# Causal stage: three GpSimd operations that wait for the end of VectorE's split of the maxima

## The chip, the cores and the metric

The kernel runs on one core of one Trainium2 chip. The metric is the device time of one execution in microseconds. Engines: TensorE (PE in the profile; PEld its weight loads), VectorE (DVE), ScalarE (ACT), GpSimd (POOL) and SyncE (SP, which here only issues DMAs). Each engine works through its own queue in order; semaphores order them against each other.

## What is computed

A block of attention with a residual and a layer norm, then a routed feed-forward part with a residual and a layer norm, on `x` of 8 x 1024 x 256 in float32. The change lies in the first part, the causal attention with 16 heads of 16:

```python
xn = (x - mu) / jnp.sqrt(var + 1e-06) * ln_g + ln_b
qkv = xn @ w_qkv.T + b_qkv
scores = jnp.einsum('bhqd,bhkd->bhqk', q, k) * scale
scores = jnp.where(causal[None, None], scores, -jnp.inf)
probs = jax.nn.softmax(scores / TEMP, axis=-1)
gate = jnp.clip(jax.nn.sigmoid(xn @ w_ent.T + b_ent), 0.1, 2.0)
out = jnp.einsum('bhqk,bhkd->bhqd', probs * gate, v)
x = _layernorm(x + (out @ w_out.T + b_out) * 0.1)
```

Behind it, `x` is also multiplied with two routing tokens (`jnp.einsum('bnd,d->bn', x, routing_token)`), for which the first part prepares the sums.

## The kernel before

The causal stage is `causal_attention`. It runs over 16 units u = 2b + hg: batch b (0 to 7) and half hg of its heads (0 or 1, eight heads each). A unit has 96 beats n; each engine's program is written out beat by beat in a function `step(b, hg, mid)`, and the same beat number in two engines' programs means that they are meant to be at about the same place. In a beat TensorE makes one block of scores of the unit 32 beats ahead (`psS`, L884) and one transposed block of the present unit (`psT`, L893, with the mask L896), VectorE takes the row maxima of the first (L663, L666), ScalarE the exponentials of the second (L570). Both rings of PSUM banks hold three blocks: TensorE's score n needs VectorE's maximum n-3, its transposed score n needs ScalarE's exponential n-3. Every fourth pair of beats TensorE multiplies with the values (L865).

Work that is not of the inner loop is hung on beats by tables of slots (`PJ_SLOT`, `Y_SLOT`, `OT_SLOT` and so on). All that TensorE does at these slots goes through one PSUM bank, `psM`, so each task waits until the task before it has been taken out of the bank. The ones that matter here:

- **The split of the maxima.** The row maxima of half a unit (four heads) are brought into three bf16 parts by five small VectorE operations `maxima(uu, half, stage)`: two reductions (L618, L620), then three subtractions with both inputs in SBUF (L623, L625, L628). Each raises `m_chain` by one. Half 1 of unit u is done at beats 32, 33, 34 of unit u, half 0 of unit u+1 at beats 81, 82, 83. TensorE transposes the parts (L808, beats 37 and 87), VectorE copies them out (L634), SP stores them and loads them again as three rows of `qs` (L375, L378), which TensorE needs at beat 48, and at beat 0 of the next unit.
- **The projections of unit u+2**, four pieces k = 0 to 3 (L840). TensorE starts one at a slot of `PJ_SLOT` (hg 0: 23, 28, 33, 39; hg 1: 9, 15, 20, 26), ScalarE takes the bf16 high part (L539) and VectorE the remainder `rest` (L730) two beats later, ScalarE the middle part (L546) four later, GpSimd the low part `lo` (L479) five later. `rest` has two buffers, so VectorE's `rest` of piece k needs `lo` of piece k-2 (`need(v, pj_lo, e - 1)`). SP stores the parts at beats 35 and 45 (hg 0), 22 and 33 (hg 1) (L352, L353), and loads them stacked (L367, L369) from beat 48 on.
- **The epilogue of batch b-1**, in units with hg = 0: GpSimd adds the bias to the residual (`xres`, L452, beat 20), four pieces of the output projection follow (`Y_SLOT` 66, 71, 76, 81; L847), and for each piece, counted from its slot: VectorE sums at +2 (L745), statistics at +3 and +5 (L750, L755), GpSimd makes `rstd2` at +6 (L485, L487), VectorE normalizes at +7 (L775), GpSimd multiplies with the two tokens at +9 (`prod`, L495), ScalarE sums these up at +11 (`junk`, L562, four operations with an accumulator, ahead of its exponential of that beat), SP stores `xn` at +11 (L400).

Flags say which of these a unit has: `main` and `ahead` for the units 0 to 15, `epi` for hg 0 and b from 1 to 8, `proj` while u+2 is below 16.

Of the kernel before, what the change touches and what calls it, by code (L numbers as in the profile page):

```python
# [40 lines left out]
def need(eng, sem, value):  # L41

    if isinstance(value, int) and value <= 0:
        return
    eng.wait_ge(sem, value)
# [9 lines left out]
def causal_attention(nc, x, ln_g, ln_b, w_qkvT, b_qkv, w_ent, b_ent, w_outT, b_out, toks_in, stat_dram, part_dram, x1_dram, scol, ident):  # L55

    with ExitStack() as ctx:
# [6 lines left out]
        def sem(name):  # L64
            return ctx.enter_context(nc.semaphore(name))
# [113 lines left out]
        m_chain = sem("m_chain")  # L179
# [50 lines left out]
        def flags(b, hg, mid):  # L230
            u = 0 if mid else 2 * b + hg

            def ok(v, n):
                return mid or 0 <= v < n
            return dict(
                main=ok(u, UNITS), tail=ok(u - 1, UNITS), ahead=ok(u + 1, UNITS), proj=ok(u + 2, UNITS),
                pre=hg == 0 and ok(b + 1, B), epi=hg == 0 and ok(b - 1, B),
                vals=hg == 1 and ok(b + 1, B), norm=hg == 1 and ok(b + 2, B))
# [59 lines left out]
        def every_step(eng, step):  # L298

            for b, hg in ((-1, 0), (-1, 1), (0, 0), (0, 1), (1, 0), (1, 1)):  # L300
                step(b, hg, False)
            for b, hg in [(b, hg) for b in range(2, B) for hg in range(2)] + [(B, 0)]:
                step(b, hg, False)
# [106 lines left out]
        @block.gpsimd  # L410
        def _(pool):
            pool.memset(ident[:], 0.0).then_inc(consts, 1)
            pool.memset(ident_b[:], 0.0).then_inc(consts, 1)
            pool.memset(mask_qk[:], 0.0).then_inc(consts, 1)
            pool.memset(mask_kq[:], 0.0).then_inc(consts, 1)
            pool.memset(mhalf[:], -0.5).then_inc(consts, 1)
            pool.memset(eps_in[:], LN_EPS).then_inc(consts, 1)
            pool.memset(eps_out[:], OUT_EPS).then_inc(consts, 1)
            pool.wait_ge(consts, 7)
            for m in (ident, ident_b):  # L420
                pool.affine_select(out=m[:], in_=m[:], compare_op=ALU.not_equal, fill=1.0, base=0,
                                   pattern=[[-1, P]], channel_multiplier=1).then_inc(consts, 1)
            pool.affine_select(out=mask_qk[:, 512 - P:512], in_=mask_qk[:, 512 - P:512], compare_op=ALU.is_ge, fill=NEG, base=0,
                               pattern=[[-1, P]], channel_multiplier=1).then_inc(consts, 1)
            pool.affine_select(out=mask_kq[:], in_=mask_kq[:], compare_op=ALU.is_ge, fill=NEG, base=0,
                               pattern=[[1, P]], channel_multiplier=-1).then_inc(consts, 1)

            def deviations(e):

                need(pool, mv_done, NT * (e + 1))  # L430
                need(pool, xn_ready, NT * e)
                pool.tensor_tensor(rstd[:], mv[:, :, 1], eps_in[:], ALU.add).then_inc(rs_chain, 1)
                need(pool, rs_chain, e + 1)
                pool.tensor_tensor(rstd[:], rstd[:], mhalf[:], ALU.pow).then_inc(rstd_ready, 1)

            deviations(0)

            def step(b, hg, mid):
                f = flags(b, hg, mid)
                u = 2 * b + hg  # L440
                for n in range(BEATS):
                    if not mid and (b, hg, n) == (-1, 0, 46):
                        need(pool, pj_lo, 4)
                        for g in range(2):
                            need(pool, k_ones, g)
                            pool.memset(ks[g][QK_ROWS:QK_ROWS + PARTS, :, :], 1.0).then_inc(k_ones, 1)
                        need(pool, k_ones, 2)
                    if f["epi"] and n == 20:

                        need(pool, xr_in, 16 * b)  # L450
                        need(pool, bo_ok, 1)
                        pool.tensor_tensor(xres[:], xres[:], bo[:].unsqueeze(1).to_broadcast([P, NT, H]), ALU.add)\  # L452
                            .then_inc(xr_ok, 1)
                    if f["norm"] and n == STAT_SLOT + 13:
                        deviations(b + 2)
                    if f["vals"] and n == VX0_SLOT:

                        need(pool, v_gate, 3 * (b + 2))
                        need(pool, v_sum, 8 * (b + 1) + 4)
                        pool.tensor_tensor(vx[0][:, :, :, 0:HD], vx[0][:, :, :, 0:HD],  # L460
                                           gate[:, 3, :].unsqueeze(2).unsqueeze(3).to_broadcast([P, NT, HG, HD]),
                                           ALU.mult).then_inc(vx_ok[0], 1)
                    if f["main"] and hg == 0 and n == VX1_SLOT:

                        need(pool, v_sum, 8 * (b + 1))
                        need(pool, av, ITEMS * u)
                        pool.tensor_tensor(vx[1][:, :, :, 0:HD], vst[:].rearrange("p t (h d) -> p t h d", d=HD),
                                           gate[:, 3, :].unsqueeze(2).unsqueeze(3).to_broadcast([P, NT, HG, HD]),
                                           ALU.mult).then_inc(vx_ok[1], 1)
                    if f["proj"] and n - 5 in PJ_SLOT[hg]:  # L470

                        k = PJ_SLOT[hg].index(n - 5)
                        half, isk = divmod(k, 2)
                        e = 4 * (u + 2) + k
                        dst = kp if isk else qp
                        cols = slice(512 * half, 512 * half + 512)
                        need(pool, pj_mid, e + 1)
                        need(pool, pj_rest, e + 1)
                        pool.tensor_tensor(dst[:, 2, cols], rest[:, k % 2, :], dst[:, 1, cols], ALU.subtract).then_inc(pj_lo, 1)  # L479
                    if f["epi"] and n - 6 in Y_SLOT:  # L480
                        k = Y_SLOT.index(n - 6)
                        i = 4 * (b - 1) + k
                        t = slice(2 * k, 2 * k + 2)
                        need(pool, y_ag, 2 * i + 2)
                        pool.tensor_tensor(rstd2[:, t], mv2[:, t, 1], eps_out[:, t], ALU.add).then_inc(rs2_chain, 1)  # L485
                        need(pool, rs2_chain, i + 1)
                        pool.tensor_tensor(rstd2[:, t], rstd2[:, t], mhalf[:, t], ALU.pow).then_inc(rstd2_ready, 1)  # L487
                    if f["epi"] and n - 9 in Y_SLOT:

                        k = Y_SLOT.index(n - 9)  # L490
                        i = 4 * (b - 1) + k
                        need(pool, y_done, 2 * i + 2)
                        need(pool, s_dot, 2 * ROUTES * i if b < B else 2 * ROUTES * 4 * (B - 1) + 2 * k)
                        for route in range(ROUTES if b < B else 1):
                            pool.tensor_tensor(prod[:, route, :, :], xn[:, 2 * k:2 * k + 2, :],  # L495
                                               toks[:, route:route + 1, :].to_broadcast([P, 2, H]), ALU.mult).then_inc(s_prod, 1)

            every_step(pool, step)

        @block.scalar  # L500
# [1740 lines left out]
```

## Time and profile before

| | us |
|---|---|
| median of 3 runs | 2561.33 (2559.6 to 2568.53) |
| the profiled execution | 2560.69 |
| its span | 2559.0 |
| TensorE busy | 2332.1 (91%) |
| VectorE busy | 1833.1 (72%) |
| ScalarE busy | 1463.9 (57%) |
| GpSimd busy | 639.6 (25%) |

The causal stage fills roughly the first 1380 us of the span, a unit in its middle about 82. "Busy" is the share in which an engine has an instruction running; the page's 40 slices show TensorE at nine tenths in nearly all slices of the stage, and VectorE at seven to eight. In a timeline, a row gives start, duration, engine, line, operation, out<-in, the shape and a count of merged instructions, and in brackets the engine's idle time ahead of it with what ended it.

### The profile page before, as it was taken

The numbers are of one execution on the slowest core, as the hardware profiler recorded it, in microseconds if no ns is written. First come the engines' busy times: TensorE is split into PE (matmuls) and PEld (weight loads), VectorE is DVE, ScalarE is ACT, GpSimd is POOL, SyncE is SP. The second block draws the span as 40 slices with busy tenths as digits, with TensorE's granted clock in tenths as the row PEclk, the third lists the DMA queues.
The fourth block names the chain that finished last, engine by engine and source line by source line (L and its number), as shares of the span: only waits on it lengthen the run. The fifth ranks groups of instructions, "written<-read, shape, count | busy, mean of one in ns | idle before, by whom it ended". The sixth has DMA issues, their size and how long they took to land. (4 is left out here: it accounts for less than half of the span.)

```text
span 2559.0 us, 42696 instructions
## 1 busy us (share of the span) xinstructions
PE 2332.1 (91%) x14763; PEld 1289.3 (50%) x14763; DVE 1833.1 (72%) x5284; ACT 1463.9 (57%) x3272; POOL 639.6 (25%) x559
## 2 busy tenths in 40 slices
PE   5899999999989999999995999999999988999994
PEld 2444444444444444445432566666666654555552
DVE  3878778877878878787854667676767863577676
ACT  2366666656766666666672466666664223565552
POOL 4101211202212112121122122222221135355513
PEclk8899999999999999999997999999999997999997
DMA  7543553526444353434214000000000003333323
GB/s 131 104 76 53 104 85 72 87 48 109 77 71 86 58 109 68 67 78 67 44 35 124 17 9 17 9 17 9 11 15 9 1 12 107 85 85 88 93 55 91
DMA packets 138565, 159.17 MB, mean 62 GB/s; under 512 B 23218, under 2 KB 108637, under 8 KB 138256
## 3 DMA queue, kind: packets, MB, share of 16 engines
q1 hardware_dynamic: 128560, 140.09, 27.5%
q0 software_dynamic: 9216, 14.78, 3.1%
q8 instruction: 119, 1.95, 0.3%
q10 hardware_dynamic: 576, 1.57, 0.2%
q14 instruction: 94, 0.77, 0.1%
HBM read 105.18 MB, written 61.74 MB: 65 GB/s over the span
## 5 line engine op out<-in xcount | busy, mean ns | idle before, releaser
L570 ACT ACTIVATE pf<-psT 128x512 f32<-128x512 f32 (+3 forms) x1536 | 671.5, 496 | 378.5 <-PE psT L896 285.6
L663 DVE CUSTOM_DVE_ANT_0 psS<-psS,mask_qk 128x128 f32<-128x128 f32 (+3 forms) x1024 | 495.1, 499 | 202.8 <-PE psS L884 200.1
L884 PE MATMUL psS<-ks,qs 96*128 96x512 bf16 (+3 forms) x1536 | 507.5, 335 | 36.7 <-DVE m L663 20.6
L893 PE MATMUL psT<-qs,ks 99*128 99x512 bf16 (+3 forms) x1536 | 492.1, 329 | 12.6 <-ACT pf L570 11.1
L666 DVE TENSOR_REDUCE m<-psS 128x1 f32<-128x512 f32 x512 | 350.4, 684 | 43.6 <-PE psS L884 40.6
L865 PE MATMUL psO<-pf,vx 128*32 128x512 f32 (+3 forms) x3072 | 293.3, 500 | 0.0
L884 PEld LDWEIGHTS psS<-ks,qs 96*128 96x128 bf16 x1536 | 151.0, 98 | 272.2 <-issue 95.7
L1433 POOL TENSOR_TENSOR l_pn<-l_pr,l_rs 128x1024 f32<-128x1024 f32 x64 | 121.4, 1897 | 547.7 <-DVE l_rs L1662 547.7
L896 PE MATMUL psT<-mask_kq,ident_b 128*128 128x128 bf16 x1024 | 223.5, 220 | 0.0
L893 PEld LDWEIGHTS psT<-qs,ks 99*128 99x128 bf16 x1536 | 150.7, 98 | 121.2 <-ACT pf L570 74.1
L1400 POOL DMA_INDIRECT chosen_scratch<-h_xb,rowT x128 | 128.6, 1005 | 120.9 <-DVE h_xb L1838 75.2
L865 PEld LDWEIGHTS psO<-pf,vx 128*32 128x32 f32 x3072 | 80.7, 110 | 134.7 <-issue 76.7
L663 DVE DVE_READ_ACCUMULATOR2_ANT m<- 128x1 f32 x1024 | 144.0, 141 | 0.0
L840 PE MATMUL psM<-xnT,wqk 128*128 128x512 f32 x244 | 133.3, 633 | 11.3 <-DVE rest L730 11.3
L1854 DVE TENSOR_REDUCE h_nm<-h_psS 128x1 f32<-128x512 f32 x128 | 82.3, 684 | 75.7 <-PE h_psS L2113 75.7
L1507 ACT ACTIVATE l_pT<-l_psP 128x512 f32<-128x512 f32 x128 | 69.5, 595 | 114.8 <-PE l_psP L2002 113.0
L896 PEld LDWEIGHTS psT<-mask_kq,ident_b 128*128 128x128 bf16 x1024 | 101.1, 99 | 61.5 <-issue 1.4
L2045 PE MATMUL l_psYZ<-l_wo,l_aT 128*128 128x256 f32 x512 | 124.6, 387 | 4.7 <-DVE l_aT L1795 4.2
L1650 DVE TENSOR_REDUCE l_nmax<-l_psS 128x8 f32<-128x1024 f32 x64 | 78.3, 1223 | 65.7 <-PE l_psS L1969 65.7
L1957 PE MATMUL l_psX<-l_xhT,l_wkv 128*128 128x512 f32 x256 | 123.1, 605 | 0.0
L1957 PE MATMUL l_psX<-l_xhT,l_wq 128*128 128x512 f32 x256 | 120.7, 606 | 2.5 <-DVE l_xhT L1646 2.5
L1957 PE MATMUL l_psX<-l_wkv,l_xhT 128*128 128x512 f32 x256 | 121.8, 599 | 0.0
(281 smaller groups left out, 4060.8 us busy)
## 6 DMA issues: line engine op xcount, KB each, us to landing
qs<-part_scratch SPq DMA_DIRECT2D x192, 128.0 KB, 6.2
ks<-part_scratch SPq DMA_DIRECT2D x192, 128.0 KB, 6.8
part_scratch<-qp SPq DMA_DIRECT2D x32, 384.0 KB, 2.6
part_scratch<-kp SPq DMA_DIRECT2D x32, 384.0 KB, 3.4
xin<-in_L_attn_x_dram SPq DMA_DIRECT2D x8, 1024.0 KB, 13.0
xres<-in_L_attn_x_dram SPq DMA_DIRECT2D x8, 1024.0 KB, 15.6
x_scratch<-xn SPq DMA_DIRECT2D x32, 256.0 KB, 2.1
l_xu<-x_scratch SPq DMA_DIRECT2D x16, 512.0 KB, 3.9
```

What stands on the lines that cost most here:

```text
L570: act.activation(pf[:, m % RING, h, 0:w], psT[:, n % 3, 0:w], ACT.Exp, scale=SCALE).then_inc(ex, 1)
L663: v.tensor_tensor_reduce(out=psS[:, ns % 3, 0:w], in0=psS[:, ns % 3, 0:w], in1=mask_qk[:, 512 - w:512], scale=1.0, scalar=-3e38, op0=ALU.a ...
L666: v.tensor_reduce(m2[:, i, j, c:c + 1], psS[:, ns % 3, 0:w], AX.X, ALU.max).then_inc(mx, 1)
L840: last = pe.matmul(to, wqk[:, part, col:col + P], xnT[:, part, 512 * half:512 * half + 512], start=part == 0, stop=part == 1)
L865: last = pe.matmul(psO[VP * h:VP * h + VP, a - 512 * c:512], vx[g][:, j, 4 * qd + h, :], pf[:, pm % RING, h, 0:w], start=j == 0, stop=j == ...
L884: pe.matmul(psS[:, ns % 3, 0:w], qs[g1][0:QK_ROWS, i, P * j:P * j + P], ks[g1][0:QK_ROWS, i, a:a + w], start=True, stop=True).then_inc(sc, 1)
L893: last = pe.matmul(psT[:, n % 3, 0:w], ks[hg][:, i, P * j:P * j + P], qs[hg][:, i, a:a + w], start=True, stop=not diag)
L896: last = pe.matmul(psT[:, n % 3, 0:P], ident_b[:], mask_kq[:], start=False, stop=True)
L1400: pool.indirect_dma_start(out=chosen[b][:, :], out_offset=bass.IndirectOffsetOnAxis(ap=rowT[:, at:at + 1], axis=0), in_=xb[b % 2][:, c, :] ...
L1433: pool.tensor_tensor(pn[:], l_pr[:], l_rs[:, 1, :].unsqueeze(2).to_broadcast([P, FH, P]), ALU.mult).then_inc(s_n, 1)
L1957: last = pe.matmul(out, lhs, rhs, start=kt == 0, stop=kt == KT - 1)
L2045: last = pe.matmul(psY, l_aT[:, ft, :], lw_o[:, ft, :], start=ft == 0, stop=ft == FT - 1)
```

## The change

Three of GpSimd's operations get one more wait, on the semaphore of the split of the maxima. `m_chain` reaches 5 (2u + 2) when half 1 of unit u is split (VectorE's beat 34), and 5 (2u + 3) when half 0 of unit u+1 is (beat 83). No instruction is added, taken out or moved in any queue.

- The bias on `xres` at beat 20 waits for half 1 of the same unit (units 2, 4, ..., 14).
- `lo` of piece k = 3, at beat 31 of units with hg = 1, waits for half 1 of the same unit (units 1, 3, ..., 13).
- The products `prod` of piece k = 1, at beat 80, wait for half 0 of the next unit (units 2, 4, ..., 14).

```diff
@@ -449,6 +449,8 @@
 
                         need(pool, xr_in, 16 * b)
                         need(pool, bo_ok, 1)
+                        if f["main"]:
+                            need(pool, m_chain, 5 * (2 * u + 2))
                         pool.tensor_tensor(xres[:], xres[:], bo[:].unsqueeze(1).to_broadcast([P, NT, H]), ALU.add)\
                             .then_inc(xr_ok, 1)
                     if f["norm"] and n == STAT_SLOT + 13:
@@ -476,6 +478,8 @@
                         cols = slice(512 * half, 512 * half + 512)
                         need(pool, pj_mid, e + 1)
                         need(pool, pj_rest, e + 1)
+                        if f["main"] and hg == 1 and k == 3:
+                            need(pool, m_chain, 5 * (2 * u + 2))
                         pool.tensor_tensor(dst[:, 2, cols], rest[:, k % 2, :], dst[:, 1, cols], ALU.subtract).then_inc(pj_lo, 1)
                     if f["epi"] and n - 6 in Y_SLOT:
                         k = Y_SLOT.index(n - 6)
@@ -490,6 +494,8 @@
                         k = Y_SLOT.index(n - 9)
                         i = 4 * (b - 1) + k
                         need(pool, y_done, 2 * i + 2)
+                        if f["ahead"] and k == 1:
+                            need(pool, m_chain, 5 * (2 * u + 3))
                         need(pool, s_dot, 2 * ROUTES * i if b < B else 2 * ROUTES * 4 * (B - 1) + 2 * k)
                         for route in range(ROUTES if b < B else 1):
                             pool.tensor_tensor(prod[:, route, :, :], xn[:, 2 * k:2 * k + 2, :],
```

## Rows read from the trace of the kernel before

**Rows 1.** Busy time by stretch, unit 4: stretch, length, busy us (instructions), clock, DMA
```profile
411.00:493.00 82.00, 76.18 (x547) 39.57 (x546) 66.22 (x219) 57.96 (x148) 24.56 (x22) 1.00 0.51 98
```

The columns of rows 1 are PE, PEld, DVE, ACT, POOL, granted clock, DMA share and GB/s.

**Rows 2.** Waits, 248 to 1299 us: waiter <- releaser: us in total, times, longest
```profile
PE psM L808 <- DVE rest L730: 6.4, 6, 1.4
```

**Rows 3.** Timeline of unit 4, beats 28 to 37
```profile
432.73 4.54 POOL L452 TENSOR_TENSOR xres<-xres,bo 128x2048 f32<-128x2048 f32 x1 [15.83 <-DMA xres<-in_L_attn_x_dram]
...
436.64 0.68 DVE L623 TENSOR_TENSOR mr<-mn,mp 128x32 f32<-128x32 f32 x1
...
437.22 1.16 POOL L479 TENSOR_TENSOR qp<-rest,qp 128x512 bf16<-128x512 f32 x1
437.25 1.19 DVE L625 TENSOR_TENSOR mp<-mn,mp 128x32 bf16<-128x32 f32 x1
...
438.83 0.71 DVE L628 TENSOR_TENSOR mp<-mr,mp 128x32 bf16<-128x32 f32 x1
...
440.08 0.74 DVE L730 SCALAR_TENSOR_TENSOR rest<-psM,bqk,qp 128x512 f32<-128x512 f32 x1
...
440.87 0.26 PE L808 MATMUL psM<-ident_b,mp 128*96 128x128 bf16 x1 [1.31 <-DVE rest L730]
```

**Rows 4.** Timeline, the same place in unit 2 and in unit 12
```profile
274.60 1.42 DVE L623 TENSOR_TENSOR mr<-mn,mp 128x32 f32<-128x32 f32 x1
...
278.77 0.74 DVE L730 SCALAR_TENSOR_TENSOR rest<-psM,bqk,qp 128x512 f32<-128x512 f32 x1
...
1091.21 1.15 DVE L623 TENSOR_TENSOR mr<-mn,mp 128x32 f32<-128x32 f32 x1
...
1093.80 0.75 DVE L730 SCALAR_TENSOR_TENSOR rest<-psM,bqk,qp 128x512 f32<-128x512 f32 x1
```

**Rows 5.** Timeline, the same place in unit 14
```profile
1244.76 2.86 DVE L623 TENSOR_TENSOR mr<-mn,mp 128x32 f32<-128x32 f32 x1
...
1248.31 0.23 PE L884 MATMUL psS<-ks,qs 96*128 96x128 bf16 x1 [2.65 <-DVE m L663]
```

**Rows 6.** Timeline of unit 4, beats 79 to 92
```profile
477.61 2.53 POOL L495 TENSOR_TENSOR prod<-xn,toks 128x512 f32<-128x512 f32 x2 [1.21 <-DVE xn L775]
...
480.17 0.42 ACT L562 ACTIVATE junk<-prod 128x256 bf16<-128x256 f32 x1 [0.53 <-POOL prod L495]
...
480.36 0.71 POOL L487 TENSOR_TENSOR rstd<-rstd,mhalf 128x2 f32<-128x2 f32 x1
...
481.83 0.18 DVE L628 TENSOR_TENSOR mp<-mr,mp 128x32 bf16<-128x32 f32 x1
...
482.41 0.34 PE L893 MATMUL psT<-qs,ks 99*128 99x384 bf16 x1 [0.46 <-ACT pf L570]
...
482.53 0.72 DVE L775 TENSOR_SCALAR xn<-xn,mv,rstd 128x256 f32<-128x256 f32 x2
...
485.91 0.42 ACT L562 ACTIVATE junk<-prod 128x256 bf16<-128x256 f32 x1 [1.94 <-POOL prod L495]
...
489.80 0.66 PE L822 MATMUL psM<-ident,oT 128*128 128x128 f32 x4 [0.85 <-DVE AO L652]
```

**Rows 7.** Timeline of unit 3, beats 30 to 48
```profile
355.98 1.16 POOL L479 TENSOR_TENSOR kp<-rest,kp 128x512 bf16<-128x512 f32 x1 [2.90 <-ACT kp L546]
...
358.74 0.12 DVE L623 TENSOR_TENSOR mr<-mn,mp 128x32 f32<-128x32 f32 x1
...
364.55 0.27 SPq L378 DMA_DIRECT2D qs<-max_scratch  x1
...
370.19 0.38 PE L884 MATMUL psS<-ks,qs 96*128 96x512 bf16 x1
```

**Rows 8.** Timeline of unit 7's end, where TensorE waits for the reloaded maxima
```profile
737.90 0.25 SPq L378 DMA_DIRECT2D qs<-max_scratch  x1
...
740.25 0.39 PE L884 MATMUL psS<-ks,qs 96*128 96x512 bf16 x1 [1.29 <-DMA qs<-max_scratch]
```

**Rows 9.** The page's DMA issues: KB each, median us from issue to landing
```profile
part_scratch<-kp SPq DMA_DIRECT2D x32, 384.0 KB, 3.4
```

## The prediction

> **What bounds the kernel now.** The diff touches GpSimd alone, and only in the causal stage, so I read that stage first by its units (front: a unit is half of the heads of one batch, 96 beats). In unit 4 TensorE is busy 76.18 us of 82, VectorE 66.22, ScalarE 57.96, GpSimd 24.56 [rows 1]. No engine is full: TensorE's queue is in order, three scores and three transposed scores can be in flight, and each engine in turn holds it up. So a short stall of VectorE or ScalarE may vanish in these buffers, and one over some two or three beats (a beat is about 0.85 us here) goes into the time. The list of waits tells where that already happens on a path that a new wait touches: TensorE waits 6.4 us in 6 places, at the transposes of the maxima, for VectorE's `rest` [rows 2]. Then I read the timeline at the two splits of the maxima of a unit, half 1 at beats 32 to 34 and half 0 of the next unit at beats 81 to 83.
>
> **What the change can give.** At beats 32 to 34 of an even unit, VectorE's three small subtractions run beside GpSimd's work on SBUF. Their usual time is 0.18 us each; in unit 4 they take 0.68, 1.19 and 0.71, and they end within 0.06 us of the end of a GpSimd operation: L623 ends at 437.32 where `xres` ends at 437.27, L625 at 438.44 where the first `lo` part ends at 438.38 [rows 3]; the second `lo` part follows and L628 meets it. They are held up until the GpSimd operation is through. This costs VectorE 2.04 us in that unit (2.58 less three times 0.18). The Trainium skill states the same for two inputs from SBUF ("SBUF — State Buffer", section "Who interferes with whom"), and by that rule alone the change would be a gain; it is the second rival below. At the other two places nothing is held up before: in unit 3 the last `lo` part ends at 357.14 and L623, at 358.74, takes 0.12 us [rows 7]; at beat 81 of unit 4 the products of `k == 1` end at 480.14, and L628 takes 0.18 [rows 6].
>
> **First wait, the bias on `xres` (beat 20, units 2, 4, ..., 14).** GpSimd's queue is in order. Behind the waiting instruction stand the `lo` parts k = 0 and k = 1 (beats 28 and 33). VectorE's `rest` of k = 2 (beat 35) needs the `lo` of k = 0, because it writes over the buffer that this one reads, and TensorE's transposes of the maxima (beat 37) need that `rest`: they share the bank, and TensorE idles 1.31 us for it already (440.87) [rows 3]. So the new wait puts a long operation in front of something that is late. In numbers, for unit 4: without the hold-ups L623 to L628 would end 1.17 us after L623 starts (TensorE's score of beat 34 is there at about 0.5, its maximum takes 0.47, L628 0.18, by the trace's own durations). Then `xres`, 4.49 us from start to start (432.73 to 437.22), then `lo` k = 0, 1.16, then two hand-overs of about 0.07. `rest` k = 2 starts 6.97 us after L623: 436.64 + 6.97 = 443.61 in place of 440.08, that is 3.53 late [rows 3]. In the same way unit 2 gives 274.60 + 6.97 - 278.77 = 2.80, the least, and unit 12 gives 1091.21 + 6.97 - 1093.80 = 4.38, the most [rows 4]; units 6, 8 and 10 lie between (3.04, 4.05, 3.76). Sum of six: 21.6 us. The gain from the hold-ups is already in it. Nothing hides it: TensorE stands at beat 37 in either kernel, and once `rest` is there everything runs as before, only later. (By GpSimd's spans in place of start to start, 4.54 for 4.49, it would be 0.3 us more in all. The Trainium skill, "Perfetto Trace Analysis", section "GPSIMD Engine Instruction", says to trust the spacing of starts rather than spans; here the two differ by 1% and it makes no odds.)
>
> Unit 14 has no projections left, so nothing queues behind `xres`. There L623 takes 2.86 us and TensorE then idles 2.65 us for VectorE's maximum [rows 5]. That goes away: -2.6 us. `xres` itself is needed only at beat 68.
>
> Two DMA effects of the first wait. SP sends the parts at beat 35 when `lo` k = 1 is done, about 1.5 us later against the rest than now, so just ahead of the store of the maxima. Such a part lands after 3.4 us in the median [rows 9]; if the small store waits for it, its reload starts up to 2.5 us later. In unit 3 (same distance of beats) the reload is issued at 364.55 and TensorE needs it at 370.19, 5.64 us on [rows 7]; where TensorE did wait for a reload it came 2.35 us after its issue (737.90, 740.25) [rows 8]. Cover 3.3 us: price 0, at most 1 us a unit.
>
> **Second wait, `lo` k = 3 of an odd unit (beat 31; units 1, 3, ..., 13).** It moves from 355.98 to the end of L628, in unit 3 358.74 + 1.17 = 359.9 [rows 7], nearly 4 us. Nobody on an engine needs it before beat 30 of the next unit; behind it in GpSimd's queue is the gate on `vx` at beat 66. Only SP waits: its two stores of parts go to about 361.1 to 362, a little ahead of the store of the maxima, whose reload has the same cover as above, again 0 with 1 us a unit as a bound. It gives nothing either, as L623 there was not held up.
>
> **Third wait, products of k = 1 (beat 80, units 2, 4, ..., 14).** They start at 477.61 now and would start after L628, 482.01, plus some 0.07: 4.5 us later. ScalarE adds them up (`junk`) at beat 82, ahead of the exponentials of beat 82; it starts that at 480.17, the moment the products are ready, its exponentials follow, and TensorE's beat 85 waits for the first of these (482.41, idle 0.46) [rows 6]. There is no slack at all in this chain, so it is late by the whole 4.5. Also behind the waiting instruction is `rstd2` of k = 2, and VectorE stops at beat 83 for it: 482.08 + 2.53 for the products + 0.93 (from their end at 480.14 to that of `rstd2` at 481.07 now) = 485.5 in place of 482.53, 3.0 late, inside ScalarE's 4.5 [rows 6]. Can it be made up? The products of k = 2 are 3.0 late too, so ScalarE's next sum, ahead of which it idles 1.94 (485.91), is only 3.0 late [rows 6]. But TensorE's own chain from beat 85 (values, transposes of the maxima, copy, the output transposes at 489.80, where it waits for VectorE [rows 6]) keeps the 4.5 except for some 0.2 where VectorE waits now. So I take 4.3, with 3.0 as the lower end: 7 x 4.3 = 30.1 (21 to 31.5).
>
> **Sum.** 21.6 - 2.6 + 30.1 = 49.1 us. The profiled execution takes 2560.69 us (0.64 under the median of the runs, no difference), so 2560.7 + 49.1 = 2609.8, say 2610. The later stages have no changed line and shift as a whole.
>
> **Rivals.**
> (a) Only one of the two costs stays: ScalarE and TensorE take back most of the third wait in the next unit's start (ScalarE is busy only 58 of 82 us [rows 1]), so that 1 to 2 us of it remain per unit: 2561 + 19 + 7 x 1.5 = about 2590. Against it: both are bound by each other's order, and free time of ScalarE is waiting for TensorE. Chance 0.13.
> (b) Faster: the hold-ups go and what GpSimd does later is hidden. This has one condition, that `lo` k = 0 comes before VectorE's `rest` of k = 2 would have to wait for it. Then the 6.4 us of TensorE's idling at the transposes [rows 2] and unit 14's 2.65 [rows 5] go: 2552, and 2548 if the rest of VectorE's held-up time counts as well. It turns at `xres` plus `lo` taking about 3 us (in unit 2 from 274.60 + 1.17 to `rest` at 278.77 [rows 4]), where they take 5.65. By the Trainium skill's rule named above this is what the edit would bring. Chance 0.03.
> (c) The stores of parts that now meet the store of the maxima delay the reload past its cover, in odd and even units: 14 x 1 to 2 us on top, 2624 to 2638. For it: the collision is new. Against: cover 3.3. Chance 0.10.
> (d) The costs of first and third wait are mostly absorbed by the three-deep buffers, and what is left cancels against the gain: within 0.5%, 2550 to 2573. Against: both stalls are over three beats long and start where TensorE is idle already. Chance 0.04.
> The forecast itself, 2600 to 2620: 0.70.
>
> **How the numbers follow.** Range: forecast, rival (a) and the lower half of (c) hold about 0.88, so from 2590 to 2624 leaves some 0.2 out on both sides together. About 0.5% (13 us) is what a measurement of this kernel can tell from no change. Faster by more than that: below 2548, only the far end of (b), 0.02. Within: (d) and the rest of (b), 0.05. Slower: 0.93.
>
> **What would show it.** In the profile after: L623, L625, L628 all near 0.18 us at beats 32 to 34 of even units, also where they were long; `xres` starting right after L628; `rest` k = 2 idle some 4 us before it, put down to GpSimd's `lo`; TensorE's L808 in units 2 to 12 idle for about 5 us in place of 1.31; ScalarE idle about 5 us ahead of `junk` of k = 1 in place of 0.53; even units 7 to 8 us longer, odd ones as before, unit 14 about 2 us longer. It is wrong if even units grow by under 4 us, if VectorE's small subtractions stay long (then something else held them), or if TensorE shows waits for the reload of the maxima.

## The result, and the profile after

| | before | changed |
|---|---|---|
| median of six runs, us | 2561.35 | 2632.45 (2631.36 to 2633.78) |
| span of the profiled execution, us | 2559.0 | 2630.9 |

The ratio is 1.0274, 95% interval 1.0259 to 1.0289: slower by 71 us, where 49 were forecast, and outside the range (2590 to 2624).

The timeline of unit 4 of the changed kernel, at the place of [rows 3] (start, duration, engine, line, operation, out<-in, shapes, count; lines have moved by 2 to 6, so L629, L631, L634 are the three subtractions, L454 is `xres`, L483 `lo`, L736 `rest`, L814 the transposes of the maxima, L871 the product with the values):

```profile
449.19 0.18 DVE L629 TENSOR_TENSOR mr<-mn,mp 128x32 f32<-128x32 f32 x1
449.30 0.18 DVE L631 TENSOR_TENSOR mp<-mn,mp 128x32 bf16<-128x32 f32 x1
...
450.24 0.19 DVE L634 TENSOR_TENSOR mp<-mr,mp 128x32 bf16<-128x32 f32 x1
...
450.59 4.50 POOL L454 TENSOR_TENSOR xres<-xres,bo 128x2048 f32<-128x2048 f32 x1 [21.14 <-DVE mp L634]
...
455.05 1.15 POOL L483 TENSOR_TENSOR qp<-rest,qp 128x512 bf16<-128x512 f32 x1
...
456.29 0.75 DVE L736 SCALAR_TENSOR_TENSOR rest<-psM,bqk,qp 128x512 f32<-128x512 f32 x1 [4.37 <-issue]
...
457.10 0.34 PE L814 MATMUL psM<-ident_b,mp 128*96 128x128 bf16 x1 [4.97 <-DVE rest L736]
457.23 0.63 PE L890 MATMUL psS<-ks,qs 96*128 96x512 bf16 x1
...
458.22 3.64 PE L871 MATMUL psO<-pf,vx 128*32 128x512 f32 x16
```

The three subtractions are free of hold-ups, `xres` starts behind the third, `lo` of k = 0 behind `xres`, and `rest` of k = 2 when that one is done, 7.10 us after the first subtraction starts (6.97 forecast). TensorE idles 4.97 us in place of 1.31 [rows 3]. Then comes what the forecast lacks: its score block takes 0.63 us and its 16 products with the values 3.64. In the kernel before, at the same place of unit 4:

```profile
440.97 0.38 PE L884 MATMUL psS<-ks,qs 96*128 96x512 bf16 x1
...
441.50 1.92 PE L865 MATMUL psO<-pf,vx 128*32 128x512 f32 x16
```

Busy time by stretch of the changed kernel points to why (stretch, length, then PE, PEld, DVE, ACT, POOL busy with their counts, the granted share of TensorE's clock, DMA share, GB/s). The first three rows are around the stall at beat 37 of unit 4, the last two around the one at beat 85:

```profile
451.00:456.00 5.00, 1.12 (x9) 0.53 (x7) 0.76 (x2) 1.50 (x3) 5.00 (x2) 1.00 0.00 0
456.00:463.00 7.00, 5.90 (x24) 1.86 (x25) 2.92 (x8) 1.84 (x4) 2.47 (x3) 0.51 0.36 119
463.00:471.00 8.00, 7.08 (x51) 3.27 (x49) 5.19 (x17) 3.71 (x12) 1.16 (x1) 1.00 0.20 69
500.00:506.00 6.00, 1.03 (x8) 0.54 (x7) 2.85 (x8) 2.37 (x10) 3.87 (x5) 0.82 0.00 0
506.00:511.00 5.00, 5.00 (x23) 1.19 (x22) 1.67 (x8) 3.25 (x12) 2.83 (x4) 0.53 0.16 52
```

TensorE was idle for most of 451 to 456 (busy 1.12 of 5 us). From 456 to 463 it is granted 0.51 of its clock, that is the lower level, 1.2 GHz in place of 2.4, and it is busy for 5.90 of the 7 us, at half speed; from 463 on the clock is 1.00 again. The same stands behind the stall at beat 85. The Trainium skill, "TensorE: Matmul & The Clock Gate", section "HAM oscillation — how this bites in real kernels", describes this for a kernel that waits for data between pieces of work; the rows above agree.

The place of [rows 6], unit 4 of the changed kernel (L501 the products, L568 ScalarE's sums, L781 VectorE's normalization, L899 the transposed score of beat 85):

```profile
500.77 0.19 DVE L634 TENSOR_TENSOR mp<-mr,mp 128x32 bf16<-128x32 f32 x1
...
501.10 2.50 POOL L501 TENSOR_TENSOR prod<-xn,toks 128x512 f32<-128x512 f32 x2 [5.74 <-DVE mp L634]
...
503.63 0.42 ACT L568 ACTIVATE junk<-prod 128x256 bf16<-128x256 f32 x1 [5.04 <-POOL prod L501]
...
504.56 0.73 DVE L781 TENSOR_SCALAR xn<-xn,mv,rstd 128x256 f32<-128x256 f32 x2 [3.00 <-POOL rstd L491]
...
505.87 0.50 PE L899 MATMUL psT<-qs,ks 99*128 99x384 bf16 x1 [4.97 <-ACT pf L576]
...
507.26 3.60 PE L871 MATMUL psO<-pf,vx 128*32 128x512 f32 x16
...
511.14 0.22 PE L814 MATMUL psM<-ident_b,mp 128*96 128x128 bf16 x1
```

TensorE idles 4.97 us in place of 0.46, which is the 4.5 forecast, and VectorE 3.00 (3.0 forecast). From the transposed score of beat 85 to the transposes of the maxima it then needs 511.14 - 505.87 = 5.27 us, in the kernel before 3.00.

Set out over the units, from the starts of the transposed scores of beats 0, 48 and 85 and of the transposes of the maxima in both traces, after minus before, in us:

| part | forecast | measured |
|---|---|---|
| first wait, beat 0 to the transposes at beat 37, units 2 to 12 | +21.6 | +22.4 |
| first wait, unit 14 | -2.6 | -2.7 |
| third wait, stall at beat 85 (+31.4) and what is made up behind it (-1.6) | +30.1 | +29.8 |
| TensorE slower from the transposes to beat 48, units 2 to 12 | 0 | +12.8 |
| TensorE slower from beat 85 to the transposes, units 2 to 14 | 0 | +15.1 |
| odd units | 0 | -4.9 |
| sum | +49.1 | +72.5 (spans: 71.9) |

The +12.8 is the difference to a kernel that itself loses 1.6 us to a low clock at this place in unit 6; against the 10.63 us of its other units it is 14.4.

The odd units have no place where the forecast has work for the change, and they gain: the kernel before has five short stretches in units 2 to 13 in which the clock is down, four of them in units 5, 7, 9 and 11, where the changed kernel has one. One, in unit 5 of the kernel before:

```profile
558.00:563.00 5.00, 3.46 (x25) 2.23 (x23) 4.82 (x22) 3.15 (x6) 0.00 (x0) 1.00 0.00 0
564.00:568.00 4.00, 4.00 (x21) 0.77 (x19) 1.50 (x6) 0.93 (x2) 0.00 (x0) 0.57 0.02 4
```

That unit is 1.7 us longer (80.9 against 79.2) than it is in the changed kernel, without the low stretch. These come and go from run to run at such places; behind the 4.97 us stalls the low clock is in all 13 places of the changed kernel.

### The profile page after: what moved, and what is told of

It is laid out like the page before. It is cut to its first block and busy times, and to the rows that moved or that the text cites. A ratio compares the mean times of both kernels' runs of the same rounds, so it can differ in the third digit from the quotient of the medians.

```text
span 2630.9 us, 42696 instructions
## 1 busy us (share of the span) xinstructions
PE 2352.5 (89%) x14763; PEld 1293.8 (49%) x14763; DVE 1821.5 (69%) x5284; ACT 1467.6 (56%) x3272; POOL 638.8 (24%) x559
## 5 line engine op out<-in xcount | busy, mean ns | idle before, releaser
L899 PE MATMUL psT<-qs,ks 99*128 99x512 bf16 (+3 forms) x1536 | 496.2, 331 | 41.3 <-ACT pf L576 39.7
L871 PE MATMUL psO<-pf,vx 128*32 128x512 f32 (+3 forms) x3072 | 308.3, 521 | 0.0
L899 PEld LDWEIGHTS psT<-qs,ks 99*128 99x128 bf16 x1536 | 151.2, 99 | 145.5 <-ACT pf L576 97.5
L871 PEld LDWEIGHTS psO<-pf,vx 128*32 128x32 f32 x3072 | 82.4, 112 | 144.2 <-issue 79.2
```

The costliest lines, as they stand in the source:

```text
L871: last = pe.matmul(psO[VP * h:VP * h + VP, a - 512 * c:512], vx[g][:, j, 4 * qd + h, :], pf[:, pm % RING, h, 0:w], start=j == 0, stop=j == ...
L899: last = pe.matmul(psT[:, n % 3, 0:w], ks[hg][:, i, P * j:P * j + P], qs[hg][:, i, a:a + w], start=True, stop=not diag)
```

## The experiments

All medians are set against the kernel before as it was measured beside each run (2560.6 to 2561.9).

**The three waits one by one.** Each run keeps one of the three added waits.

> Only the first wait (xres, units 2, 4, ..., 14). In the changed kernel TensorE idles 4.97 us at beat 37 of unit 4 and then its granted clock reads 0.50 to 0.52 from 456 to 463 us, where the kernel before reads 1.00. Theory A (stall plus the clock that falls after it): the whole growth of the first halves of the even units comes with this wait alone, 5.9 + 6.4 + 4.3 + 6.2 + 5.5 + 6.9 for units 2 to 12 and -2.6 for unit 14, +32.6 us, about 2594, with the clock at 0.5 behind each of six stalls. Theory B (the extra comes from stores of parts that meet the store of the maxima, or from the waits acting together): +19 us as predicted, 2580, and the rest shows up in the other runs.

> Only the second wait (lo of k = 3, odd units). Theory A: 0, within 1 us of 2561, since nobody but SP needs it before the next unit. Theory B (the stores of parts that meet the store of the maxima delay its reload): odd units 1 to 3 us longer, +7 to +20 us, with TensorE waiting for the reload at beat 48.

> Only the third wait (products of k = 1, units 2, 4, ..., 14). Theory A (stall plus low clock): the growth of the second halves alone, 6.6 + 6.6 + 6.3 + 6.1 + 6.0 + 6.3 + 6.9 = +44.8 us, about 2606, clock near 0.5 after the wait at beat 85. Theory B: only the predicted +30, 2591.

| wait | median, us | ratio, 95% interval | what the profile shows |
|---|---|---|---|
| first | 2588.32 | 1.0116 (1.0091 to 1.0141) | idle 4.97 at beat 37 of all six units; from there to beat 48 12.4 to 12.9 us, before 10.63 |
| second | 2559.33 | 0.9991 (0.9976 to 1.0006) | no new stall |
| third | 2602.87 | 1.0171 (1.0147 to 1.0195) | idle 4.97 at beat 85 of all seven; from there to the transposes 4.4 to 5.6 us, before 3.00 |

Above the kernel before, 27.0, -2.0 and 41.5 make 66.5 of the 71 us. The missing 4.6 lie within the intervals of the three, so the waits act alone as far as can be measured, and a cost of their meeting is not shown. Theory A's sizes hold within 3 to 6 us, those of theory B (19 and 30) do not. For the second wait, the stores of parts did move right ahead of the store of the maxima. The first row is this store in unit 3 of the kernel before, the others are from unit 3 of the changed kernel:

```profile
362.05 0.34 SPq L375 DMA_DIRECT2D max_scratch<-mt  x1
...
374.18 0.49 SPq L353 DMA_DIRECT2D part_scratch<-kp  x1
...
374.77 0.60 SPq L375 DMA_DIRECT2D max_scratch<-mt  x1
...
379.04 0.27 SPq L378 DMA_DIRECT2D qs<-max_scratch  x1
...
382.40 0.39 PE L890 MATMUL psS<-ks,qs 96*128 96x512 bf16 x1
```

From the store to the reload it takes 4.27 us (379.04 - 374.77) in place of 2.50 (364.55 [rows 7] - 362.05), and the reload is 3.4 us ahead of its use, where 2.35 are needed [rows 8]. So rival (c) had its collision, and about 1 us of cover was left in this unit.

**Is it the clock, or work that piled up?** In the run with the first wait alone TensorE gets something to do while it waits:

```diff
+                    if f["main"] and f["proj"] and f["epi"] and n == M1_SLOT:
+                        need(pe, ex, BEATS * u + n + 2 - 3)
+                        for _ in range(20):
+                            pe.matmul(psT[:, (n + 1) % 3, :], ident_b[:], mask_qk[:], start=True, stop=True)
                     if n in todo:
                         misc(n, 0)
```

> The first wait alone, and TensorE does 20 extra matmuls (128x512 bf16, results never read) at beat 37 ahead of the transposes of the maxima, so that it is busy for some 4.4 us of the 4.97 it idles there. Theory A (the 2.2 us that each stall costs beyond its length come from the clock that falls because TensorE is idle): the clock stays at 1.00, the stretch from the transposes to beat 48 is 10.6 us again in place of 12.4 to 12.9, and the time falls by 6 x 2.2 = 13 us from 2588 to about 2575. Theory B (the stretch is slower for another reason, such as work that piled up behind the stall): it stays at 12.4 to 12.9 and the time at 2588.

2572.47 us, ratio 1.0046 (1.0029 to 1.0062), 15.9 us less than without the extra matmuls. The timeline of unit 4, then its busy time by stretch:

```profile
444.15 4.26 PE L907 MATMUL psT<-mask_qk,ident_b 128*128 128x512 bf16 x19 [0.28 <-ACT pf L572]
...
448.86 0.26 PE L810 MATMUL psM<-ident_b,mp 128*96 128x128 bf16 x1 [0.45 <-DVE rest L732]
...
449.49 1.92 PE L867 MATMUL psO<-pf,vx 128*32 128x512 f32 x16
```

```profile
443.00:448.00 5.00, 4.72 (x26) 2.28 (x26) 0.66 (x2) 1.25 (x3) 5.00 (x3) 1.00 0.00 0
448.00:455.00 7.00, 6.55 (x41) 2.67 (x40) 4.20 (x12) 3.16 (x8) 2.25 (x2) 1.00 0.37 121
```

The wait is as long as before, the 16 products take 1.92 us again, and the stretch to beat 48 is 10.63 us in all six units. The extra matmuls are the only thing that was added, so the 1.8 to 2.3 us by which this stretch was longer are the clock's, and the clock follows TensorE's idling. (The stretches give 12.9 us of the 15.9; the rest is the changing low stretches elsewhere and the scatter of the runs.) The same for the whole change, with 20 more extra matmuls at beat 85 (into the score bank that comes next):

```diff
+                    if f["epi"] and f["ahead"] and n == 85:
+                        need(pe, mx, BEATS * us + ns + 2 - 3)
+                        for _ in range(20):
+                            pe.matmul(psS[:, (ns + 1) % 3, :], ident_b[:], mask_qk[:], start=True, stop=True)
```

> All three waits, and 20 extra matmuls of TensorE at beat 37 (units 2 to 12) and at beat 85 (units 2 to 14), so that the clock has no long idle stretch. By theory A, what is left is the sum that I predicted, 21.6 - 2.6 + 30.1 = 49, less what the kernel before itself loses to the clock (five places of 1.6 us, about -8): 2602 to 2611, in place of 2632, with the stretches behind both stalls as long as in the kernel before (10.63 and 3.00 us). If the clock explains the first place only: about 2618 or more, with 4.4 to 5.6 us from beat 85 to the transposes.

2603.74 us, ratio 1.0175 (1.0154 to 1.0196): 28.7 us of the change's cost are gone with all three waits still in place, and the distance from beat 85 to the transposes is 3.01 us in all seven units, that from the transposes at beat 37 to beat 48 10.63 in all six. The even units 2 to 14 are then 48.0 us longer than in the kernel before, or 49.7 without the 1.6 us that this one loses in its unit 6: the forecast's 49.1, once the clock is held. Unit 4 of this run:

```profile
493.72 4.49 PE L895 MATMUL psS<-mask_qk,ident_b 128*128 128x512 bf16 x20
493.85 2.51 POOL L501 TENSOR_TENSOR prod<-xn,toks 128x512 f32<-128x512 f32 x2 [5.75 <-DVE mp L634]
...
498.63 0.34 PE L903 MATMUL psT<-qs,ks 99*128 99x384 bf16 x1 [0.42 <-ACT pf L576]
...
501.64 0.22 PE L814 MATMUL psM<-ident_b,mp 128*96 128x128 bf16 x1
```

**Does a shorter stall keep the clock?** The third wait alone, for an earlier count:

```diff
-                            need(pool, m_chain, 5 * (2 * u + 3))
+                            need(pool, m_chain, 5 * (2 * u + 2) + 2)
```

> The third wait alone, but only for the two reductions at beat 81, which end 2.2 us before L628. The stall at beat 85 should be 2.7 us in place of 4.97. If the clock falls only behind the long stall (unit 14 of the kernel before idles 2.65 us and keeps 1.00), the cost is 2.25 - 0.25 = 2.0 us a unit, +14, about 2575, clock 1.00. If every stall lowers the clock in proportion: 41.5 x 2.25 / 4.5 = +21, 2582.

2584.28 us, ratio 1.0089 (1.0072 to 1.0106): 22 us, near the second figure, but not in proportion to anything. The stall itself is as long as it should be, 2.75 to 2.81 us, but the clock behind it is down in six of the seven units; units 4 and 6, around beat 85:

```profile
489.62 0.34 PE L895 MATMUL psT<-qs,ks 99*128 99x384 bf16 x1 [2.81 <-ACT pf L572]
...
655.51 0.34 PE L895 MATMUL psT<-qs,ks 99*128 99x384 bf16 x1 [2.79 <-ACT pf L572]
```

```profile
484.00:489.50 5.50, 2.82 (x17) 1.68 (x15) 5.50 (x20) 2.62 (x12) 3.46 (x5) 1.00 0.02 6
489.50:494.00 4.50, 4.38 (x22) 1.01 (x23) 2.09 (x9) 3.39 (x13) 3.31 (x4) 0.62 0.17 58
650.00:655.00 5.00, 2.72 (x16) 1.62 (x14) 5.00 (x17) 2.13 (x10) 3.40 (x4) 1.00 0.02 4
655.00:659.50 4.50, 3.94 (x31) 1.52 (x31) 3.48 (x13) 3.68 (x13) 3.38 (x4) 1.00 0.17 58
```

The same stall, TensorE without a gap ahead of it in both, and once 0.62, once 1.00. The stalls add 16.2 us in this profile (2.3 each), of which 0.6 are made up behind them, and the low clock 10.9 us more from beat 85 to the transposes, summed over the seven; the odd units are 3.1 us shorter than in the kernel before. So a stall of 2.8 us is dangerous, not safe.

My reason for the first figure, unit 14 of the kernel before, which keeps its clock behind 2.65 us [rows 5], was one draw. Four of the other runs leave the first half of unit 14 as it was: the ones with the second wait alone, with the third alone, with the third for the earlier count, and the next one. TensorE idles 2.43 to 2.78 us at this place, and the clock falls in all four. In the run with the second wait alone:

```profile
1249.26 0.23 PE L886 MATMUL psS<-ks,qs 96*128 96x128 bf16 x1 [2.78 <-DVE m L665]
```

```profile
1249.00:1253.00 4.00, 3.64 (x19) 1.21 (x23) 2.43 (x10) 0.98 (x2) 0.00 (x0) 0.57 0.03 6
```

**Who ends the stall at beat 85?** The third wait alone, with the products of k = 1 moved behind `rstd2` of k = 2 in GpSimd's queue:

```diff
-                    if f["epi"] and n - 9 in Y_SLOT:
+                    if f["epi"] and n in (Y_SLOT[0] + 9, Y_SLOT[1] + 11, Y_SLOT[2] + 9, Y_SLOT[3] + 9):
 
-                        k = Y_SLOT.index(n - 9)
+                        k = (Y_SLOT[0] + 9, Y_SLOT[1] + 11, Y_SLOT[2] + 9, Y_SLOT[3] + 9).index(n)
```

> The third wait alone, with rstd2 of k = 2 put ahead of the products of k = 1 in GpSimd's queue, so that VectorE's normalization at beat 83 no longer stands behind them. If ScalarE's sum of the products ends the stall, as I predicted (4.5 us against VectorE's 3.0), nothing changes: about 2603, TensorE idle 4.97 at beat 85. If VectorE's stop is part of it: up to 3 us a unit less, 2582 to 2595.

2606.07 us, ratio 1.0170 (1.0153 to 1.0188), the same as with the third wait alone (1.0171). Unit 4:

```profile
489.54 2.55 POOL L497 TENSOR_TENSOR prod<-xn,toks 128x512 f32<-128x512 f32 x2 [1.15 <-issue]
...
489.92 2.31 DVE L777 TENSOR_SCALAR xn<-xn,mv,rstd 128x256 f32<-128x256 f32 x2
...
492.12 0.42 ACT L564 ACTIVATE junk<-prod 128x256 bf16<-128x256 f32 x1 [5.10 <-POOL prod L497]
...
494.36 0.50 PE L895 MATMUL psT<-qs,ks 99*128 99x384 bf16 x1 [5.02 <-ACT pf L572]
```

VectorE no longer waits for `rstd2`, and TensorE's idle time is 5.02 us all the same: ScalarE's sums end the stall. The row of VectorE holds a surprise, told at the end.

**What the first wait costs by what stands behind it.** `xres` goes to beat 34 in GpSimd's queue, behind the `lo` parts, once with the wait and once without. In a third run `lo` of k = 1 waits for the same count as well, in the units with hg = 0. The edit of the first:

```diff
-                    if f["epi"] and n == 20:
+                    if f["epi"] and n == 34:
 
                         need(pool, xr_in, 16 * b)
                         need(pool, bo_ok, 1)
+                        if f["main"]:
+                            need(pool, m_chain, 5 * (2 * u + 2))
```

> Only the first wait, but with xres moved in GpSimd's queue from beat 20 to beat 34, behind the lo parts of k = 0 and k = 1. If the cost of the first wait is what queues behind it (my step), it goes entirely, and what remains is the gain: TensorE idles 0.46 us at beat 37 in units 2 to 10, as in unit 12 before, in place of 1.39, 1.31, 1.39, 0.79, 1.07 (-3.7 us), and unit 14 loses its 2.65: about 2555. Rival: the cost comes from xres running at beats 34 to 40 itself (it holds up something of VectorE there): then 2565 or more.

> No new wait; only xres moved from beat 20 to beat 34 in GpSimd's queue. If the gain of the run with both (2548.7) comes from the order, this gives the same, 2549 within 3 us. If the wait is needed: xres starts as soon as lo of k = 1 is through, about 0.2 us after L625 starts, and holds up L628 for up to 4 us in units 2 to 12; and in unit 14 L623 stays at 2.9 us: 2565 to 2580.

With the wait: 2548.72 us, ratio 0.9955 (0.9940 to 0.9970), faster than the kernel before by 12.6 us. Without it: 2593.98 us, ratio 1.0127 (1.0108 to 1.0145). Unit 2 of the run with the wait:

```profile
275.91 1.16 POOL L481 TENSOR_TENSOR kp<-rest,kp 128x512 bf16<-128x512 f32 x1 [4.54 <-ACT kp L548]
275.96 1.15 DVE L625 TENSOR_TENSOR mr<-mn,mp 128x32 f32<-128x32 f32 x1
...
277.97 4.53 POOL L454 TENSOR_TENSOR xres<-xres,bo 128x2048 f32<-128x2048 f32 x1 [0.90 <-DVE mp L630]
...
278.55 0.75 DVE L732 SCALAR_TENSOR_TENSOR rest<-psM,bqk,qp 128x512 f32<-128x512 f32 x1
...
279.35 0.26 PE L810 MATMUL psM<-ident_b,mp 128*96 128x128 bf16 x1 [0.46 <-DVE rest L732]
```

and of the run without:

```profile
276.39 1.15 DVE L623 TENSOR_TENSOR mr<-mn,mp 128x32 f32<-128x32 f32 x1
277.45 4.50 POOL L452 TENSOR_TENSOR xres<-xres,bo 128x2048 f32<-128x2048 f32 x1
277.46 4.54 DVE L625 TENSOR_TENSOR mp<-mn,mp 128x32 bf16<-128x32 f32 x1
```

So the same wait is worth 45 us at one place of the queue and costs 27 at another. At beat 34 nothing is behind `xres` whose delay reaches TensorE: from the transposes to beat 48 it takes 10.63 us. Without the wait `xres` starts 0.01 us ahead of L625, which then takes 4.54 us for its 32 elements. This time is above the 2565 to 2580 that I expected, and again by the clock: against the run with the wait, the transposes of units 2 to 12 and the same place of unit 14 come 28.0 us later in all, and the stretches from there to beat 48 are 14.8 us longer, as the clock falls in all seven units. Of the 12.6 us that the run with the wait gains, 4.8 are the earlier transposes of units 2 to 12 (3.7 expected) and 2.7 are unit 14 (2.65 expected); the rest is that the low-clock stretches of the kernel before (five in units 1 to 13) have become two in this profile. That part depends on the run: it is not shown to be a lasting gain.

> xres behind the lo parts at beat 34 and waiting for the split, as in the run before (2548.7), and lo of k = 1 of the even units waiting for it too. L623 then takes 0.18 us in all even units and TensorE's idle 0.46 us at beat 37 goes: -3 us, about 2546. Rival: lo of k = 1 is late for VectorE's rest of k = 3 (beat 41) or for SP's stores at beat 35, and it is no faster or slower than 2549.

2549.59 us, ratio 0.9947 (0.9930 to 0.9963), no different from 0.9955; the 2546 expected is not reached. All subtractions are at 0.19 us or less, but TensorE still idles 0.45 us at beat 37, for `rest` of k = 2, which starts no earlier; the last 1 us of hold-up was off the path.

## Why the prediction was wrong, step by step

- **"`rest` k = 2 starts 6.97 us after L623", 21.6 us for six units:** held, 7.10 and 22.4 us. Unit 14: -2.6 forecast, -2.7.
- **"Nothing hides it ... and once `rest` is there everything runs as before, only later":** this is the step that failed. Nothing hid it, but TensorE did not run as before: behind each stall it ran at the lower level of its clock, for 12.8 us in all behind the first wait's stalls. The runs with extra matmuls show that the idling causes this: with them, everything does run as before, only later.
- **Third wait, "4.3 us a unit":** the stall (4.5) and what is made up (0.2) held, and so did ScalarE as the one who ends it. The same missing term, 15.1 us, stands here too, where TensorE idles as long. Unit 14, for which "about 2 us longer" was forecast, is 4.2 longer by it.
- **Second wait, price 0:** held (ratio 0.9991), with the collision of the stores and less cover than I had counted.
- **Rivals:** (a) fell, since almost nothing of the third wait was made up. (c) named 2624 to 2638 and the time landed there, and that is luck: its mechanism is not what made the time, as TensorE's one wait for a reload is 1.4 us, before 1.3. (b) had its condition right: when `lo` of k = 0 comes before `xres` (moved to beat 34), the wait is a gain, to 2548.7; in the change itself it does not come before. (d) fell.
- **The range:** it had bounds for every stall and every DMA, and none for how fast TensorE works after a stall. With a price of 2 us for each of 13 stalls of 5 us the sum would have been 75 us. [Rows 5] showed a long idle time with the clock kept behind it, which other runs of the same code did not repeat, and the clock of 1.00 in [rows 1] got no term for what a new stall changes in it. The chances do not fit the range either: the 0.88 counts the lower half of (c), 2624 to 2631, which lies above it.

## What to carry to other kernels

Before an operation is made to wait on an in-order engine, list what is queued behind it and who waits for that: here it decided between -12.6 and +27 us for one and the same wait (some 5 of the 12.6 are not shown to last). When a change adds idle time to TensorE, price the stall and the slower stretch behind it; here a stall that grew by 4.5 us cost 6.4 (44.9 us over the seven places at beat 85), and the clock's part came back only when TensorE was kept busy. GpSimd held VectorE up most here where a tiny VectorE operation with two SBUF inputs met a long one of GpSimd (4.54 us in place of 0.18): order the long one behind it, and keep the wait that guarantees the order.

## What the hardware showed that I had not expected

- The clock fell behind 13 of 13 stalls of 4.97 us in the changed kernel, behind all 20 of the same length in the runs with the first wait alone, the third alone and the other order, and behind six of seven of 2.8 us. At the place of [rows 5], with 2.43 to 2.78 us, it fell in four runs and was kept in the kernel before. In the kernel before it also falls now and then where TensorE idled less: behind the 1.39 us at beat 37 of unit 6, and not behind the same 1.39 us of unit 2. What tells the one case from the other at the same stall (units 4 and 6 above) is open; the runs do not show it.
- VectorE's normalization, with one tensor as input, is held up by GpSimd as well. It takes 401 to 414 ns in all 64 instances of the kernel before, none of which runs at the same time as a GpSimd operation; in the run with the other order of GpSimd's queue the 15 instances that overlap `prod` take 1046 to 1372:

```profile
L777 DVE TENSOR_SCALAR xn<-xn,mv,rstd x64: 400/406/1372, 312.8 to 1425.4; 128x256 f32<-128x256 f32 x64
```

The Trainium skill, "SBUF — State Buffer", section "Who interferes with whom", lists `tensor_scalar` among the operations that can take the port pair which VectorE shares with GpSimd; this row agrees. The forecast for another order of the queues has to count it.
